# Graph attention layer, one core: weights and logits moved behind the selection copy, VectorE's small work redistributed over the slots, and two pairs of instructions merged

## Chip, core and metric

One core of a Trainium2 chip runs the whole program. The metric is the device time of one execution in microseconds, the median of the runs. TensorE is the matmul engine, VectorE (DVE in profiles), ScalarE (ACT) and GpSimd (POOL) are the others, and SyncE (SP) issues DMAs. They run their own instruction streams in order and wait for one another on semaphores.

## What is computed

A graph attention layer over 12,500 nodes of 256 features and 200,000 edges sorted by receiver, with 8 heads of 32, a residual and a layer norm:

```python
sent = nodes[senders] @ Wi + bi          # (edges, 8, 32)
recv = nodes[receivers] @ Wj + bj
x = mish(sent + recv)                    # z * tanh(softplus(z))
logits = einsum('ehk,k->eh', x, a_w) + a_b
maxs = segment_max(logits, receivers)
unnorm = exp(logits - maxs[receivers])
weights = unnorm / segment_sum(unnorm, receivers)[receivers]
out = segment_sum(sent * weights[:, :, None], receivers)
return layernorm(x_in + out)
```

Everything is float32. Mish is formed as z (1 - 2/(1 + (1 + e^z)^2)): an exponential, a cut at 1e9, a square of (e + 1), Ln of (that + 1), a second exponential of its negative, and `(e - 0.5) * z` with the factor -2 in the score weights.

## The kernel before

A first part (to some 230 us) projects the nodes to "sent" and "received" rows in DRAM and makes tables. The change doesn't touch it. The main part walks over 107 **windows** of at most 128 receiving nodes and 15 tiles of 128 edges each. A window is worked in 4 **groups** of tiles (4, 4, 4 and 3 tiles, `width`), and each engine's program is written out as a sequence of **slots**, `slot(i, g)`, one for each window i and group g. Within a slot an engine works on groups of several windows at once. `behind(i, g, lag)` gives the group `lag` slots back (or ahead, where lag is negative), and `i.shift(-3)` is the window three back. The order of the statements in `slot` is the engine's order: nothing else schedules it. `iterations` writes eleven windows out at the start and some more at the end, and in between a hardware loop whose body holds 4 windows, so every engine takes a branch once in 4 windows, behind slot 3.

What one group goes through:

- VectorE makes `sel` (edge to node selection, L1168), TensorE transposes it to PSUM (L926), ScalarE copies it to `selT` (L772, "selection copy"), two slots ahead of use.
- TensorE forms `z_ps` from the gathered sent rows (L890, transposed in) and `r_buf` times `selT` (L893), in two halves `hf` of the 256 features, each in its own PSUM bank. `z_ps` has two buffers (`par`), so slot g reuses what slot g - 2 used, and each half waits until the Mish product of its half has read it (`h_done`).
- ScalarE: first exponential (L758, both halves in one instruction), VectorE: cut (L1140), ScalarE: Square (L776) and Ln (L786). One slot later: second exponential (L753, one instruction per half) and VectorE's Mish product `mish` (L1113, one per half), which reads `z_ps` again.
- TensorE: scores (L905) two slots behind. Those of a window's first group also wait for `lt_done`, the copies named next.
- Once per window ScalarE copies `logit` (L739) and `tcol` (L744; node and edge indices of a window to come) out of PSUM, at the front of slot 2. VectorE scans `logit` forward and backward in slot 2 (L1200, L1201), TensorE carries the ends over tiles (L933, L934, waiting for `scan_done`), VectorE scans again in slot 3 (L1174, L1209) and takes `diff` (L1215). TensorE turns it (L944), and ScalarE makes the weights with two exponentials (L763, L764) in slot 0.
- VectorE multiplies the sent rows by the weights (L1182, "messages", `lag` 8), and TensorE sums them per node (L952, "output products", `lag` 10) into `acc_ps`. GpSimd's gathers (L658) refill the buffers.
- Per finished window, on VectorE: `den` (L1145, waits for the last output products), `rden` (L1150), `y` (L1187), `yx = y + x` (L1156), statistics (L1159) and aggregate (L1195), then ScalarE's Ln and Exp of the variance (L782, L790), four small refinements on VectorE (`refine_a` to `refine_d`, L1082 to L1097) and `scale_rows` (L1102). SyncE loads indices, steps, received rows and x, and stores `y_buf`, each behind its semaphore.

On VectorE, slot by slot before the change: slot 1 refinements, `den`, `rden`, `y`; slot 2 `scale_rows`, `yx` and the two first scans; slot 3 statistics, the second scans, aggregate, `dl`, `src_i`, `diff`. Every slot has the Mish product of the group before, the cut, `sel` and messages.

Of the kernel before, what the change touches and what calls it, by code (L numbers as in the profile page):

```python
# [8 lines left out]
ALU = mybir.AluOpType  # L9
ACT = mybir.ActivationFunctionType  # L10

P = 128
# [79 lines left out]
def gnn_program(nc, x, src, dst, wi, bi, wj, bj, aw, ab, out):  # L92
# [22 lines left out]
    with ctx:  # L115
# [587 lines left out]
        def _(act):  # L703
# [25 lines left out]
            def blocks_path():  # L729

                def slot(i, g):
# [3 lines left out]
                    if g == 2:  # L735
# [12 lines left out]
                    j, h = behind(i, g, 1)  # L748
                    if j.exists:
                        act.wait_ge(ln_done, j.count(GROUPS, h + 1))  # L750
                        w = width(h) * P
                        for hf in range(2):
                            act.activation(e_buf[:, 1 - par, hf, 0:w], e_buf[:, 1 - par, hf, 0:w], ACT.Exp,  # L753
                                           scale=-1.0).then_inc(r_done, 1)

                    if i.exists:
                        act.wait_ge(z_done, i.count(GROUPS, g + 1))
                        act.activation(e_buf[:, par, :, 0:cols], z_ps[:, par, :, 0:cols], ACT.Exp).then_inc(exp_done, 1)  # L758

# [8 lines left out]
                    j, h = behind(i, g, -2)  # L768
                    if j.exists:
                        act.wait_ge(selT_tr, j.count(GROUPS, h + 1))  # L770
                        w = width(h) * P
                        act.activation(selT[:, par, 0:w], selT_ps[:, 0:w], ACT.Copy).then_inc(selT_done, 1)  # L772
# [6 lines left out]
                    b = i.shift(-4)  # L779
                    if g == 0 and b.exists:  # L780
                        act.wait_ge(mv_done, b.count(1, 1))
                        act.activation(lnv[:, :], mv[:, 1:2], ACT.Ln, bias=eps_sb[:, 0:1]).then_inc(lnv_done, 1)  # L782
# [5 lines left out]
                    if g == 0 and b.exists:  # L788
                        act.wait_ge(lnv_done, b.count(1, 1))
                        act.activation(rs0[:, :], lnv[:, :], ACT.Exp, scale=-0.5).then_inc(rs0_done, 1)  # L790

# [39 lines left out]
        def _(pe):  # L831
# [41 lines left out]
            def blocks_path():  # L873

                def slot(i, g):
# [3 lines left out]
                    if i.exists:  # L879
# [18 lines left out]
                    if j.exists:  # L898
                        pe.wait_ge(h_done, j.count(2 * GROUPS, 2 * h + 2))
# [85 lines left out]
        def _(dve):  # L985
# [119 lines left out]
            def blocks_path():  # L1105

                def mish(j, h, par, hf):

                    w = width(h) * P
                    if hf == 0 and j.positive(GROUPS, h - 1):  # L1110
                        dve.wait_ge(score_done, j.count(GROUPS, h - 1))
                    dve.wait_ge(r_done, j.count(2 * GROUPS, 2 * h + hf + 1))
                    dve.scalar_tensor_tensor(h_buf[:, par, hf, 0:w], e_buf[:, par, hf, 0:w], 0.5, z_ps[:, par, hf, 0:w],  # L1113
                                             ALU.subtract, ALU.mult).then_inc(h_done, 1)

                def slot(i, g):
# [17 lines left out]
                    j, h = behind(i, g, 1)  # L1134
                    if j.exists:
# [242 lines left out]
```

## Time and profile before

| | before |
|---|---|
| median of 3 runs | 2521.05 us (2517.63 to 2523.34) |
| the profiled execution | 2523.52 us, of which the span is 2521.9 us |
| TensorE (PE) busy | 2320.3 us, 92% of the span |
| VectorE (DVE) busy | 2125.9 us, 84% |
| ScalarE (ACT) busy | 2049.1 us, 81% |
| GpSimd (POOL) busy | 1723.1 us, 68% |
| mean granted TensorE clock | 0.978 of full speed |
| chain that ended last, by engine | PE 30%, DVE 25%, ACT 23%, issue 18% |

"Busy" is the time in which an engine had an instruction under way. Instructions of VectorE and ScalarE overlap by a little under 0.1 us when they follow each other directly, so it is starts that measure a sequence, not lengths. The chain follows each step back to what released it; "issue" is time in which the engine waited for nothing that the profile shows. In timelines, several instructions of the same line are merged into one row with their count (x2, x16).

### The profile page before, as it was taken

The numbers are of one execution on the slowest core, as the hardware profiler recorded it, in microseconds if no ns is written. First come the engines' busy times: TensorE is split into PE (matmuls) and PEld (weight loads), VectorE is DVE, ScalarE is ACT, GpSimd is POOL, SyncE is SP. The second block draws the span as 40 slices with busy tenths as digits, with TensorE's granted clock in tenths as the row PEclk, the third lists the DMA queues.
The fourth block names the chain that finished last, engine by engine and source line by source line (L and its number), as shares of the span: only waits on it lengthen the run. The fifth ranks groups of instructions, "written<-read, shape, count | busy, mean of one in ns | idle before, by whom it ended". The sixth has DMA issues, their size and how long they took to land.

```text
span 2521.9 us, 61235 instructions
## 1 busy us (share of the span) xinstructions
PE 2320.3 (92%) x17807; PEld 1784.8 (71%) x17807; DVE 2125.9 (84%) x5603; ACT 2049.1 (81%) x3408; POOL 1723.1 (68%) x1829
## 2 busy tenths in 40 slices
PE   3997899999999999999999999999999999999997
PEld 2775677777777777777777777777777777777775
DVE  4786699888888888888888888888888888888887
ACT  1343989888888888888888889888888888888894
POOL 3566777776777767767776677677667776777770
PEclk8998999999999999999999999999999999999999
DMA  6886444444344444434444444344444444444440
GB/s 182 280 297 227 125 129 131 130 126 118 113 127 117 118 117 127 116 116 120 125 117 114 118 124 122 115 118 123 119 118 118 125 118 116 121 124 118 129 116 24
DMA packets 167573, 330.18 MB, mean 131 GB/s; under 512 B 46331, under 2 KB 92001, under 8 KB 167378
## 3 DMA queue, kind: packets, MB, share of 16 engines
q0 software_dynamic: 90208, 252.28, 34.1%
q1 hardware_dynamic: 77202, 76.35, 10.1%
q14 instruction: 137, 1.12, 0.1%
q8 instruction: 26, 0.43, 0.1%
HBM read 273.42 MB, written 56.64 MB: 131 GB/s over the span
## 4 chain that ended last, share of the span: by engine, by line
PE 30%; DVE 25%; ACT 23%; issue 18%; DMA 2%; DVEq 1%; POOL 0%; SPq 0%; POOLq 0%; ACTq 0%
PE pm L952 9%; ACT e_buf L776 8%; DVE s_buf L1182 5%; ACT e_buf L753 5%; ACT e_buf L786 5%; DVE h_buf L1113 4%; DVE e_buf L1140 4%; PE z_ps L893 4%; PE z_ps L890 3%; DVE sel L1168 3%; PE z_ps L850 3%; PE pm L926 3%; PE pm L905 3%; ACT selT L772 2%; DVE yx L1156 1%
## 5 line engine op out<-in xcount | busy, mean ns | idle before, releaser
L658 POOL DMA_INDIRECT s_buf<-sent_rows,src_i x1605 | 1603.0, 999 | 630.4 <-issue 468.1
L952 PE MATMUL pm<-s_buf,sel 128*128 128x264 f32 x3210 | 817.0, 398 | 4.0 <-DVE y L1187 4.0
L1113 DVE SCALAR_TENSOR_TENSOR h_buf<-e_buf,z_ps 128x512 f32<-128x512 f32 (+1 forms) x856 | 538.4, 651 | 250.0 <-ACT e_buf L753 177.6
L952 PEld LDWEIGHTS pm<-s_buf,sel 128*128 128x128 f32 x3210 | 598.7, 197 | 88.2 <-DVE s_buf L1182 4.8
L893 PE MATMUL z_ps<-selT,r_buf 128*128 128x512 f32 (+1 forms) x1712 | 584.8, 423 | 0.0
L776 ACT ACTIVATE e_buf<-e_buf 128x1024 f32<-128x1024 f32 (+1 forms) x428 | 431.2, 1007 | 150.6 <-DVE e_buf L1140 140.0
L890 PE MATMUL z_ps<-ident,s_buf 128*128 128x128 f32 x3210 | 495.6, 274 | 25.7 <-DVE h_buf L1113 13.6
L890 PEld LDWEIGHTS z_ps<-ident,s_buf 128*128 128x128 f32 x3210 | 400.5, 141 | 138.6 <-DVE h_buf L1113 34.0
L1182 DVE TENSOR_TENSOR s_buf<-s_buf,pm 128x1024 f32<-128x1024 f32 (+1 forms) x428 | 487.2, 1138 | 1.6 <-ACT s_buf L764 1.6
L753 ACT ACTIVATE e_buf<-e_buf 128x512 f32<-128x512 f32 (+1 forms) x856 | 469.4, 597 | 6.9
L786 ACT ACTIVATE e_buf<-e_buf 128x1024 f32<-128x1024 f32 (+1 forms) x428 | 430.5, 1006 | 10.3
L758 ACT ACTIVATE e_buf<-z_ps 128x1024 f32<-128x1024 f32 (+1 forms) x428 | 410.7, 960 | 18.6 <-PE z_ps L893 18.4
L1168 DVE TENSOR_SCALAR sel<-node_col,dl 128x128 f32<-128x128 f32 x1605 | 357.2, 293 | 9.7 <-issue 9.7
L905 PE MATMUL pm<-h_buf,score_w 128*32 128x128 f32 x6420 | 277.2, 280 | 91.9 <-ACT tcol L744 89.6
L905 PEld LDWEIGHTS pm<-h_buf,score_w 128*32 128x32 f32 x6420 | 161.5, 109 | 242.4 <-ACT tcol L744 122.2
L1140 DVE TENSOR_SCALAR e_buf<-e_buf 128x1024 f32<-128x1024 f32 (+1 forms) x428 | 281.6, 658 | 23.8 <-ACT e_buf L758 22.3
L926 PE MATMUL pm<-ident,sel 128*128 128x128 f32 x1605 | 274.7, 292 | 0.8 <-ACT selT L772 0.8
L893 PEld LDWEIGHTS z_ps<-selT,r_buf 128*128 128x128 f32 x1712 | 259.9, 192 | 0.0
L772 ACT ACTIVATE selT<-pm 128x512 fp32r<-128x512 f32 (+1 forms) x428 | 243.7, 569 | 8.8 <-PE pm L926 8.5
L926 PEld LDWEIGHTS pm<-ident,sel 128*128 128x128 f32 x1605 | 171.1, 142 | 70.6 <-issue 66.1
L850 PE MATMUL z_ps<-w_part,xT_part 128*128 128x512 f32 x588 | 164.7, 418 | 16.6 <-DVE xT_part L1051 16.3
L850 PEld LDWEIGHTS z_ps<-w_part,xT_part 128*128 128x128 f32 x588 | 105.9, 194 | 42.4 <-DVE xT_part L1051 20.8
(108 smaller groups left out, 1510.0 us busy)
## 6 DMA issues: line engine op xcount, KB each, us to landing
r_buf<-received_rows SPq DMA_DIRECT2D x107, 256.0 KB
s_buf<-sent_rows,src_i POOLq DMA_INDIRECT x1605
received_rows<-rhl POOLq DMA_DIRECT2D x98, 256.0 KB, 3.3
x_buf<-in_x_dram SPq DMA_DIRECT2D x106, 128.0 KB
out_dram<-y_buf SPq DMA_DIRECT2D x106, 128.0 KB
sent_rows<-sr POOLq DMA_DIRECT2D x98, 128.0 KB, 3.1
xt<-in_x_dram SPq DMA_DIRECT2D x97, 128.0 KB, 3.5
sel<-dst_padded POOLq DMA_DIRECT2D x3, 781.5 KB, 6.2
```

Of the source, the lines that this page charges most:

```text
L658: pool.indirect_dma_start(out=s_buf[:, k, t, 0:D], out_offset=None, in_=s_dram, in_offset=bass.IndirectOffsetOnAxis(ap=src_i[:, k, t:t + 1 ...
L753: act.activation(e_buf[:, 1 - par, hf, 0:w], e_buf[:, 1 - par, hf, 0:w], ACT.Exp, scale=-1.0).then_inc(r_done, 1)
L776: act.activation(e_buf[:, par, :, 0:cols], e_buf[:, par, :, 0:cols], ACT.Square, bias=1.0).then_inc(sq_done, 1)
L786: act.activation(e_buf[:, par, :, 0:cols], e_buf[:, par, :, 0:cols], ACT.Ln, bias=1.0).then_inc(ln_done, 1)
L890: pe.matmul(z_ps[:, par, hf, t * P:(t + 1) * P], s_buf[:, k, g + GROUPS * t, f], ident[:, :], is_transpose=True, start=t == 0, stop=False)
L893: last = pe.matmul(z_ps[:, par, hf, 0:n * P], r_buf[:, k, part, f], selT[:, par, 0:n * P], start=False, stop=part == 1)
L905: last = pe.matmul(lt_ps[32 * t:32 * t + 32, :], score_w[:, h, hf, :], h_buf[:, par, hf, t * P:(t + 1) * P], start=h == 0 and hf == 0, sto ...
L926: last = pe.transpose(selT_ps[:, t * P:(t + 1) * P], sel[:, j.buf, h + GROUPS * t, :], ident[:, :])
L952: last = pe.matmul(acc_ps, sel[:, j.buf, t, :], s_buf[:, j.buf, t, :], start=t == 0, stop=h == GROUPS - 1 and t + GROUPS >= TILES)
L1113: dve.scalar_tensor_tensor(h_buf[:, par, hf, 0:w], e_buf[:, par, hf, 0:w], 0.5, z_ps[:, par, hf, 0:w], ALU.subtract, ALU.mult).then_inc(h_ ...
L1168: last = dve.tensor_scalar(sel[:, j.buf, t, :], node_col[:, :], dl[:, j.buf, t:t + 1], None, ALU.is_equal)
L1182: dve.tensor_tensor(sent, sent, weights[:, :, :, None].broadcast_to([P, width(h), HEADS, HD]), ALU.mult).then_inc(msg_done, 1)
```

## The change

ScalarE's slot: the second exponential (now one instruction over both halves) and the first one come first, then the selection copy. Behind it stand the copies of `logit` and `tcol`, now in slot 1 instead of slot 2, and the weights' two exponentials (slot 0). Variance Ln and Exp go from slot 0, window -4, to slot 3, window -3. VectorE: the Mish product is one instruction over both halves. The refinements and `scale_rows` stand in slot 0 (from 1 and 2), `y` stands ahead of the messages, `yx` in slot 1 (from 2), statistics and aggregate in slot 2 (from 3). TensorE waits, ahead of a z product, once for the whole Mish product of two groups back instead of once per half. `r_done` and `h_done` count one per group.

```diff
 # ScalarE, slot(i, g)
-                    if g == 2:
+                    j, h = behind(i, g, 1)
+                    if j.exists:
+                        act.wait_ge(ln_done, j.count(GROUPS, h + 1))
+                        w = width(h) * P
+                        act.activation(e_buf[:, 1 - par, :, 0:w], e_buf[:, 1 - par, :, 0:w], ACT.Exp,
+                                       scale=-1.0).then_inc(r_done, 1)
...
+                        act.activation(selT[:, par, 0:w], selT_ps[:, 0:w], ACT.Copy).then_inc(selT_done, 1)
+
+                    if g == 1:
                         b, m = i.shift(-1), i.shift(3)
                         if b.exists:
                             act.wait_ge(score_done, b.count(GROUPS, GROUPS))
...
-                        for hf in range(2):
-                            act.activation(e_buf[:, 1 - par, hf, 0:w], e_buf[:, 1 - par, hf, 0:w], ACT.Exp,
-                                           scale=-1.0).then_inc(r_done, 1)
...
-                        act.activation(selT[:, par, 0:w], selT_ps[:, 0:w], ACT.Copy).then_inc(selT_done, 1)
+                    b = i.shift(-3)
+                    if g == 3 and b.exists:
+                        act.wait_ge(mv_done, b.count(1, 1))
+                        act.activation(lnv[:, :], mv[:, 1:2], ACT.Ln, bias=eps_sb[:, 0:1]).then_inc(lnv_done, 1)
...
-                    b = i.shift(-4)
-                    if g == 0 and b.exists:
-                        act.wait_ge(mv_done, b.count(1, 1))
...
+                    if g == 3 and b.exists:
+                        act.wait_ge(lnv_done, b.count(1, 1))
+                        act.activation(rs0[:, :], lnv[:, :], ACT.Exp, scale=-0.5).then_inc(rs0_done, 1)
...
 # TensorE, slot(i, g)
+                        if i.positive(GROUPS, g - 1):
+                            pe.wait_ge(h_done, i.count(GROUPS, g - 1))
                         for hf in range(2):
-                            if i.positive(2 * GROUPS, 2 * (g - 2) + hf + 1):
-                                pe.wait_ge(h_done, i.count(2 * GROUPS, 2 * (g - 2) + hf + 1))
...
-                        pe.wait_ge(h_done, j.count(2 * GROUPS, 2 * h + 2))
+                        pe.wait_ge(h_done, j.count(GROUPS, h + 1))
...
 # VectorE, mish and slot(i, g)
-                    dve.scalar_tensor_tensor(h_buf[:, par, hf, 0:w], e_buf[:, par, hf, 0:w], 0.5, z_ps[:, par, hf, 0:w],
+                    dve.scalar_tensor_tensor(h_buf[:, par, :, 0:w], e_buf[:, par, :, 0:w], 0.5, z_ps[:, par, :, 0:w],
                                              ALU.subtract, ALU.mult).then_inc(h_done, 1)
...
-                        mish(j, h, 1 - par, 0)
-
-                    if g == 1 and fourth.exists:
+                        mish(j, h, 1 - par)
+
+                    if g == 0 and fourth.exists:
                         refine_a(fourth.count(1))
-                    if g == 2 and fourth.exists:
-                        dve.wait_ge(y_free, fourth.count(1, 1))
-                        scale_rows(fourth.buf, fourth.count(1))
-
-                    if g == 1 and fourth.exists:
+                    if g == 0 and fourth.exists:
                         refine_b(fourth.count(1))
-
-                    j, h = behind(i, g, 1)
-                    if j.exists:
-                        mish(j, h, 1 - par, 1)
...
-                    if g == 1 and fourth.exists:
+                    if g == 0 and fourth.exists:
                         refine_c(fourth.count(1))
...
                     if g == 2 and third.exists:
-                        dve.wait_ge(acc_read, third.count(1, 1))
-                        dve.wait_ge(x_in[third.buf], third.uses(16))
-                        if fourth.exists:
-                            dve.wait_ge(y_done, fourth.count(1, 1))
-                        dve.tensor_tensor(yx[:, :], y[:, :], x_buf[:, third.buf, :], ALU.add).then_inc(yx_done, 1)
-                    if g == 3 and third.exists:
                         dve.wait_ge(yx_done, third.count(1, 1))
                         dve.bn_stats(stats[:, :], yx[:, :]).then_inc(stats_done, 1)
...
+                    if g == 0 and fourth.exists:
+                        dve.wait_ge(y_free, fourth.count(1, 1))
+                        scale_rows(fourth.buf, fourth.count(1))
+                    if g == 1 and third.exists:
+                        dve.wait_ge(acc_read, third.count(1, 1))
+                        dve.wait_ge(x_in[third.buf], third.uses(16))
+                        if fourth.exists:
+                            dve.wait_ge(y_done, fourth.count(1, 1))
+                        dve.tensor_tensor(yx[:, :], y[:, :], x_buf[:, third.buf, :], ALU.add).then_inc(yx_done, 1)
+                    if g == 2 and third.exists:
                         dve.wait_ge(stats_done, third.count(1, 1))
                         dve.sem_inc(dve_passed, 1)
                         dve.bn_aggr(mv[:, :], stats[:, :]).then_inc(mv_done, 1)
```

In the part cut at the end, `y` (slot 1) and `refine_d` (now slot 0) move from behind the messages to in front of them, unchanged.

## Rows read from the trace of the kernel before

**Rows 1.** Stretch of one ordinary window: us, busy (x count) per engine, granted clock, DMA share, GB/s
```profile
1523.00:1543.30 20.30, 19.62 (x161) 15.26 (x160) 18.32 (x50) 18.40 (x31) 15.03 (x16) 1.00 0.44 125
```

**Rows 2.** Timeline, TensorE and its loader: start, length, line, tiles, [idle before <- releaser]
```profile
1519.97 0.30 PEld L933 LDWEIGHTS pm<-fwd,from_before 128*128 128x128 f32 x2 [0.36 <-DVE bwd L1201]
...
1534.59 0.65 PE L905 MATMUL pm<-h_buf,score_w 128*32 128x128 f32 x16 [0.55 <-ACT tcol L744]
...
1537.44 0.49 PE L890 MATMUL z_ps<-ident,s_buf 128*128 128x128 f32 x3
...
1540.25 0.30 PEld L933 LDWEIGHTS pm<-fwd,from_before 128*128 128x128 f32 x2 [0.37 <-DVE bwd L1201]
```

**Rows 3.** Timeline, ScalarE, the same window
```profile
1526.14 0.26 ACT L763 ACTIVATE pm<-pm 128x120 f32<-128x120 f32 x1 [0.81 <-PE pm L944]
...
1526.46 0.60 ACT L772 ACTIVATE selT<-pm 128x512 fp32r<-128x512 f32 x1
...
1526.94 1.07 ACT L776 ACTIVATE e_buf<-e_buf 128x1024 f32<-128x1024 f32 x1
...
1529.16 1.15 ACT L753 ACTIVATE e_buf<-e_buf 128x512 f32<-128x512 f32 x2
...
1532.05 1.06 ACT L776 ACTIVATE e_buf<-e_buf 128x1024 f32<-128x1024 f32 x1 [0.44 <-DVE e_buf L1140]
...
1534.43 1.15 ACT L753 ACTIVATE e_buf<-e_buf 128x512 f32<-128x512 f32 x2
...
1537.33 1.06 ACT L776 ACTIVATE e_buf<-e_buf 128x1024 f32<-128x1024 f32 x1 [0.36 <-DVE e_buf L1140]
...
1539.52 1.15 ACT L753 ACTIVATE e_buf<-e_buf 128x512 f32<-128x512 f32 x2
```

**Rows 4.** Timeline, VectorE, the same window
```profile
1529.83 0.69 DVE L1113 SCALAR_TENSOR_TENSOR h_buf<-e_buf,z_ps 128x512 f32<-128x512 f32 x1 [1.62 <-ACT e_buf L753]
...
1532.29 0.17 DVE L1145 TENSOR_SCALAR den<-pm 128x8 f32<-128x8 f32 x1 [0.28 <-PE pm L952]
...
1535.09 0.69 DVE L1113 SCALAR_TENSOR_TENSOR h_buf<-e_buf,z_ps 128x512 f32<-128x512 f32 x1
...
1535.69 0.41 DVE L1102 TENSOR_SCALAR y_buf<-yx,mv,rs 128x256 f32<-128x256 f32 x1
...
1536.62 0.68 DVE L1140 TENSOR_SCALAR e_buf<-e_buf 128x1024 f32<-128x1024 f32 x1
...
1537.22 0.42 DVE L1156 TENSOR_TENSOR yx<-y,x_buf 128x256 f32<-128x256 f32 x1
...
1539.80 0.39 DVE L1201 TENSOR_TENSOR_SCAN bwd<-pm,logit 128x128 f32<-128x128 f32 x1
```

**Rows 5.** Chain that ended last, whole span, its longest pieces: start, length, what
```profile
486.16 3.36 issue
...
1502.04 2.76 issue
...
1585.44 2.76 issue
...
2261.47 2.85 issue
```

**Rows 6.** Wait totals, whole span: who waited for what, us, times, longest
```profile
DVE h_buf L1113 <- issue: 65.1, 22, 3.4
```

**Rows 7.** Timeline, TensorE, in a loop window
```profile
1597.78 0.43 PE L905 MATMUL pm<-h_buf,score_w 128*32 128x128 f32 x8 [2.06 <-ACT tcol L744]
```

**Rows 8.** That stretch of the loop window, columns as in rows 1
```profile
1595.00:1600.00 5.00, 2.94 (x27) 2.04 (x26) 4.57 (x15) 4.73 (x8) 2.91 (x3) 0.81 0.66 184
```

**Rows 9.** Groups of instructions by form, 700 to 2400 us: count, busy us, mean ns
```profile
L1182 DVE TENSOR_TENSOR s_buf<-s_buf,pm 128x1024 f32<-128x1024 f32 x242 | 292.6, 1209 | 0.0
...
L1159 DVE BATCH_NORM_STATS2 stats<-yx 128x6 f32<-128x256 f32 x80 | 33.7, 421 | 0.0
...
L1092 DVE TENSOR_SCALAR nt<-nt 128x1 f32<-128x1 f32 x81 | 12.2, 151 | 0.0
```

More of the change, by code:

```diff
@@ L733, in slot @@
                     par, cols = g % 2, width(g) * P
-                    if g == 2:
+                    j, h = behind(i, g, 1)
[4 more added lines that the diff above has]
+                                       scale=-1.0).then_inc(r_done, 1)
+                    if i.exists:
+                        act.wait_ge(z_done, i.count(GROUPS, g + 1))
+                        act.activation(e_buf[:, par, :, 0:cols], z_ps[:, par, :, 0:cols], ACT.Exp).then_inc(exp_done, 1)
+                    j, h = behind(i, g, -2)
+                    if j.exists:
+                        act.wait_ge(selT_tr, j.count(GROUPS, h + 1))
+                        w = width(h) * P
+                        act.activation(selT[:, par, 0:w], selT_ps[:, 0:w], ACT.Copy).then_inc(selT_done, 1)
+                    if g == 1:
                         b, m = i.shift(-1), i.shift(3)
@@ L787, in slot @@
                                        bias=1.0).then_inc(ln_done, 1)
-                    if g == 0 and b.exists:
-                        act.wait_ge(lnv_done, b.count(1, 1))
-                        act.activation(rs0[:, :], lnv[:, :], ACT.Exp, scale=-0.5).then_inc(rs0_done, 1)
                 def body(i):
@@ L1105, in blocks_path, with mish @@
             def blocks_path():
-                def mish(j, h, par, hf):
+                def mish(j, h, par):
                     w = width(h) * P
-                    if hf == 0 and j.positive(GROUPS, h - 1):
+                    if j.positive(GROUPS, h - 1):
                         dve.wait_ge(score_done, j.count(GROUPS, h - 1))
-                    dve.wait_ge(r_done, j.count(2 * GROUPS, 2 * h + hf + 1))
-                    dve.scalar_tensor_tensor(h_buf[:, par, hf, 0:w], e_buf[:, par, hf, 0:w], 0.5, z_ps[:, par, hf, 0:w],
+                    dve.wait_ge(r_done, j.count(GROUPS, h + 1))
+                    dve.scalar_tensor_tensor(h_buf[:, par, :, 0:w], e_buf[:, par, :, 0:w], 0.5, z_ps[:, par, :, 0:w],
                                              ALU.subtract, ALU.mult).then_inc(h_done, 1)
@@ L1175, in slot @@
                                                ALU.add, ALU.max).then_inc(fwd2_done, 1)
+                    if g == 1 and third.exists:
+                        dve.wait_ge(rden_done, third.count(1, 1))
+                        dve.tensor_tensor(y[:, :].rearrange("p (h c) -> p h c", h=HEADS),
+                                          acc_ps[:, 0:D].rearrange("p (h c) -> p h c", h=HEADS),
+                                          rden[:, :, None].broadcast_to([P, HEADS, HD]), ALU.mult).then_inc(acc_read, 1)
+                    if g == 0 and fourth.exists:
+                        refine_d(fourth.count(1))
                     j, h = behind(i, g, 8)
@@ L1183, in slot @@
                                           ALU.mult).then_inc(msg_done, 1)
+                    if g == 0 and fourth.exists:
+                        dve.wait_ge(y_free, fourth.count(1, 1))
+                        scale_rows(fourth.buf, fourth.count(1))
                     if g == 1 and third.exists:
-                        dve.wait_ge(rden_done, third.count(1, 1))
-                        dve.tensor_tensor(y[:, :].rearrange("p (h c) -> p h c", h=HEADS),
-                                          acc_ps[:, 0:D].rearrange("p (h c) -> p h c", h=HEADS),
-                                          rden[:, :, None].broadcast_to([P, HEADS, HD]), ALU.mult).then_inc(acc_read, 1)
-                    if g == 1 and fourth.exists:
-                        refine_d(fourth.count(1))
-                    if g == 3 and third.exists:
+                        dve.wait_ge(acc_read, third.count(1, 1))
[4 more added lines that the diff above has]
+                    if g == 2 and third.exists:
                         dve.wait_ge(stats_done, third.count(1, 1))
```

12 lines of the change are left out of this document (removed).

## The prediction

> **What bounds the kernel now.** I read the stretches first: in an ordinary window of the steady part TensorE is busy 19.6 of 20.3 us, ScalarE 18.4, VectorE 18.3 [rows 1]. No engine has room of its own, so the order of hand-overs decides, and I turned to the chain of waits and then to the timelines of ScalarE, VectorE and TensorE. Below, "slot g" is a quarter of a window, and "exp2" is the second exponential (L753).
>
> The chain of an ordinary window closes on itself. TensorE's carry products start at 19.97 (I drop the leading 1500) and 20.28 us later again at 40.25 [rows 2]. Between them: 6.17 us of TensorE work to the weights' exponential at 26.14, then ScalarE by itself, 0.80 to the Square of slot 0, 2.22 to exp2 of slot 1 at 29.16, 5.27 to exp2 of slot 2 at 34.43 [rows 3]; 0.66 later VectorE's first Mish product at 35.09, 5.10 us of unbroken VectorE work to the end of the backward scan at 40.19 [rows 4], and 0.06 to the carry. 6.17 + 0.80 + 2.22 + 5.27 + 0.66 + 5.10 + 0.06 = 20.28. Call it **ring C**.
>
> A second ring lies 0.1 us beneath. From the carry at 19.97 TensorE works on to the last output product of slot 1, for which `den` waits until 32.29: 12.32 us [rows 2, 4]. VectorE then works from `den` to the first Mish product of slot 2: 2.80 us, of which I count 0.09 as waiting for exp2 (the product stands 0.66 behind it as in slot 1, where VectorE had been idle [rows 3, 4]; between 0 and 0.1). Then the same 5.10 and 0.06. 12.32 + 2.71 + 5.10 + 0.06 = 20.19: **ring B**.
>
> TensorE's own work is shorter than either: it idles 0.55 us ahead of the scores of slot 2, whose releaser is the copy of `tcol` on ScalarE, and its loader 0.37 us ahead of the carry, whose releaser is the backward scan [rows 2].
>
> Every fourth window comes the branch of the loop. VectorE then stands some 2.8 us; the chain shows it as a piece of "issue", 22 times between 486 and 2261, and the wait totals put it ahead of the Mish product [rows 5, 6]. Two of them that lie 83.40 us apart (1502.04, 1585.44) make the loop window 83.40 - 3 x 20.28 = 22.56. But the mean distance is (2261.47 - 486.16)/21 = 84.54. The other 1.14 us is the clock. In the loop window TensorE runs ahead of the stalled engines and stands 2.06 us ahead of the scores of slot 2; right behind, the granted clock falls to its lower level, 1.2 GHz (0.81 is the mean of a stretch that holds both levels) [rows 7, 8]. I find this in 17 of the 22 loop windows, never behind the 0.55 us waits of ordinary ones. Each costs 22 x 1.14/17 = 1.5 us.
>
> **The change, part by part.** Instructions overlap their follower by 0.08 to 0.09 us: a half Mish product is 0.69 long and the next starts 0.60 later [rows 4].
>
> *Exp2 whole.* The halves take 1.15 together; a whole in-place activation of 128x1024 takes 1.06 (the Square at 32.05 [rows 3]). I take 1.06; the other end is 1.25, two halves end to end. VectorE used to start 0.66 after exp2 began; now 1.06 + 0.06 = 1.12.
>
> *Mish whole.* Two halves occupy 1.20. The multiply of 128x1024 with one PSUM operand is 1.21 long [rows 9], 1.12 to its follower: 0.08 saved. The other end is two durations, 1.37. The Trainium skill ("VectorE: DVE Perf Modes", section on the errata with the fixed cost per instruction) puts (N+151)/0.96 ns on such an instruction, which saves 151/0.96 = 0.16 us per merge; by that each ring would be 0.08 shorter per window; no run here shows it yet.
>
> *VectorE, `den` to Mish of slot 2.* Out: two small refinements, 0.10 each (0.15 long [rows 9]). In: the residual add `yx`, 0.33 (37.22, 0.42 long [rows 4]). `den` and its reciprocal now stand next to each other; bounded by 0 and by 0.1 for the result to settle, I take 0.08. 2.71 - 0.20 + 0.33 + 0.08 = 2.92. The normalised `y` moves ahead of the messages, same sum.
>
> *VectorE, Mish of slot 2 to the scans.* Out: row scaling 0.33, `yx` 0.33, 0.08 of the merge. In: the statistics 0.34 (0.421 long [rows 9]) and the aggregate 0.10 (as a small product). 5.10 - 0.74 + 0.44 = 4.80. SP's store of a block is released earlier, its loads need nothing new: no cost. The scaling and refinements go to slot 0, where VectorE waits 1.62 us ahead of the Mish product that follows [rows 4]: hidden, and if that cover were gone they cost 0.33 + 0.2.
>
> *ScalarE.* Weights behind the selection copy: carry to Square of slot 0 loses the copy's 0.48 (it fills the 0.81 us wait ahead of them [rows 3]), so 0.80 becomes 0.32. Logits and `tcol` leave the front of slot 2, where they cost 5.27 - 2.89 - 2.19 = 0.19 (exp2 to Square as in slot 1, Square to exp2 as in slot 2 [rows 3]), and go behind the selection copy of slot 1, into the 0.44 us wait there. Variance Ln and Exp go to slot 3: 2.22 becomes 2.19.
>
> *The new series in a slot.* exp2, Mish, cut and Square now follow each other: 1.06 + 0.06 + 1.12 + 0.69 + 0.04 = 2.97 from exp2 to Square, now 2.89 and 2.90 in slots 1 and 2 [rows 3]. From Square to exp2 it is 2.19: slots 1 and 2 take 5.16 (now 5.27 and 5.09). The last group has 768 columns instead of 1024, which I put at 0.21 less per ScalarE pass, 0.27 per Mish product, 0.13 per cut (estimates by width). Slot 3, with the narrow cut, Square and Ln: 5.16 - 0.55 + 0.04 for the small Exp = 4.65. Slot 0, with narrow exp2 and Mish and two refinements that wait for each other, 0.29: 5.16 - 0.48 + 0.29 = 4.97. ScalarE and VectorE alone: 19.94 a window.
>
> *TensorE* now waits for whole products. In ring B's times the product of slot 2 is whole 12.32 + 2.92 + 1.21 = 16.45 us behind the carry; z of slot 3 starts 17.47 behind it now [rows 2], 16.9 without the `tcol` wait. That 0.45 is the least slack of the four: nothing. Its wait for `tcol` goes: the copies are due some 2 us before the scores of slot 2. What TensorE waits for next is the backward scan, 0.6 us ahead of the carry.
>
> **Sum.** Ring B: 12.32 + 2.92 + 4.80 + 0.06 = 20.10. Ring C: 1.12 + 4.80 + 0.06 + 6.17 + 0.32 + 2.19 + 5.16 = 19.82. So B binds: 0.18 a window, not the 0.46 that C gives. In the loop window the path goes from the stall through ScalarE and VectorE alone: slot 0 +0.21 (Mish -0.08, refinements +0.29), -0.03, slot 1 -0.11, slot 2 up to the scans +0.16 (1.12 + 4.80 against 0.66 + 5.10), from there to the branch -0.17 (statistics and aggregate out, 0.43; the later whole exp2 and Mish in): +0.06. Four windows: -0.54 + 0.06 = -0.48.
>
> The clock: in the loop window the 2.06 us wait breaks up. Counted from VectorE's restart, whole Mish products end at 1.0, 6.4 and 11.6 by the terms above; TensorE, with 4.4 to 4.9 us of work between, is free for the z that need them at 0.3, 5.4 and 11.3; the scans end at 15.1, TensorE is there at 14.3 (estimates). So it waits 0.7, 1.0, 0.3 and 0.8 us, and ahead of the scores of slot 2 for nothing. No piece is more than half of what stood before the falls, so I take it that the clock stays up: -1.14 per loop.
>
> 22 x (0.48 + 1.14) = 35.6, and some 20 windows outside the loop x 0.18 = 3.6: -39.2 us. The profiled execution took 2523.5 (span 2521.9, 1.6 around it); that gives 2484.3. The runs' median 2521.05 lies 2.5 below it, so 2482 for the median.
>
> **Rivals.**
> 1. *The clock still falls.* What speaks for it: I don't see what else than the long wait sets it off. Then TensorE's loss falls partly into its 0.8 us ahead of the carry; some 0.6 of 1.5 stays: 17 x 0.6 = 10, 2492. Chance 0.10.
> 2. *Logits wait in the new place*, since the scores of slot 1 and the transposed rows are only some 0.6 us old there; half of what is gained per window lost: 2500. Chance 0.07: the change then doesn't do what it says.
> 3. *The series is longer than sized* (slower). Place: exp2 to Square of every slot. Price d per slot: four windows (22.62 + 4d) + 3 x (19.94 + 4d) = 82.44 + 16d, which passes 84.54 at d = 0.13; the upper ends of the two merged instructions make d = 0.35. At d = 0.2: 85.64, 22 x 1.1 + 20 x 0.46 = 33 more, 2554. Against it: both shapes stand in the trace as other instructions. Chance 0.10.
> 4. *Nothing left*: VectorE's stretch is 0.2 us longer than sized (reciprocal, statistics) and the clock still falls: 2521. Chance 0.08.
> 5. *The loop's stall vanishes*, as VectorE's loop is 16 products and their waits shorter: 22 x (22.62 - 20.10) = 55 more, 2427. The Trainium skill ("Runtime: NRT & Kernel Launch", instruction fetch mechanics) says that a taken branch whose target is outside the two pages held forces a fetch of the page. By that rule a shorter body could escape it; 22 stalls of 22 branches agree that it doesn't now. Some 190 products and sums remain of 208, so chance 0.02.
>
> **Numbers.** Forecast 2482, chance 0.63. An error of 0.25 us per window, the size of ring B's unknowns and its lead over C, is 26 us: low 2456, and upward with rivals 1 and 2 high 2512. Left out: rivals 3, 4 and 5, 0.20. Faster than 0.2% (5 us, about what a measurement tells from no change) 0.63 + 0.10 + 0.07 + 0.02 = 0.82; same 0.08; slower 0.10.
>
> **What would show it.** Ordinary windows of 20.1 us; `den` still waiting for the output products and the carry for the backward scan; no wait for `tcol` ahead of the scores; Square 2.97 us behind exp2; loop stalls about 82.9 us apart, all alike, with the clock at its upper level throughout. Wrong if the merged instructions are longer than 1.06 and 1.21, if windows take 19.8 or 20.3, or if 84.5 stays between the stalls.

## The result and the profile after

The changed kernel takes **2432.91 us** (median, 2432.70 to 2433.22) beside 2522.2 us for the kernel before: ratio 0.9649, 95% interval 0.9632 to 0.9666. That is 89 us less where 39 were forecast. Below, "mean window" is the mean distance between starts of `y` on VectorE over some 70 windows between 800 and 2200 us, stalls included. Line numbers are those of the changed kernel: exp2 L739, Square L780, Mish product L1112, cut L1131, `den` L1136, backward scan L1196.

The page of the changed kernel: its head, busy times, the queue that carries instructions, and the chain by engine.

```profile
span 2431.4 us, 59390 instructions
...
PE 2279.8 (94%) x17807; PEld 1768.7 (73%) x17807; DVE 2108.2 (87%) x5175; ACT 2047.7 (84%) x2980; POOL 1716.2 (71%) x1829
...
q14 instruction: 26, 0.21, 0.0%
...
PE 45%; DVE 29%; ACT 12%; issue 11%; DMA 2%; DVEq 1%; POOL 1%; SPq 0%; POOLq 0%; ACTq 0%
```

The queue of instructions carries 26 packets; in the kernel before it was 137, of about 8 kB each. That is the first trace of what I had not forecast. Next, wait totals (engine, line, waited for: us, times, longest).

```profile
DVE h_buf L1112 <- ACT e_buf L739: 172.4, 227, 2.6
...
PE pm L932 <- DVE bwd L1196: 65.8, 106, 1.6
...
DVE den L1136 <- PE pm L951: 44.6, 107, 2.6
```

VectorE's 65.1 us of `issue` ahead of the Mish product [rows 6] have no successor: behind 156 us, none of the longest pieces of the chain is `issue`, where before there were 22 [rows 5]. TensorE no longer waits for `tcol` [rows 2]; the carry waits for the backward scan 0.6 us a window, as forecast. Next, one steady window, and the 5 us in which the kernel before had a clock fall [rows 1, 8] (columns as there):

```profile
1509.10:1529.18 20.08, 19.53 (x160) 15.23 (x160) 18.11 (x45) 18.46 (x27) 15.08 (x16) 1.00 0.43 126
1595.00:1600.00 5.00, 5.00 (x38) 3.76 (x36) 3.96 (x13) 4.76 (x8) 3.50 (x5) 1.00 0.29 92
```

The granted clock is 1.00 in both, so TensorE is at the upper level, 2.4 GHz; over the whole span the mean is 0.987, before it was 0.978. Now the timelines of that window, TensorE first, then VectorE, then ScalarE.

```profile
1509.10 0.38 PE L932 MATMUL pm<-fwd,from_before 128*128 128x1 f32 x2 [0.61 <-DVE bwd L1196]
...
1523.10 0.64 PE L904 MATMUL pm<-h_buf,score_w 128*32 128x128 f32 x16
...
1529.18 0.38 PE L932 MATMUL pm<-fwd,from_before 128*128 128x1 f32 x2 [0.55 <-DVE bwd L1196]
```

```profile
1521.40 0.17 DVE L1136 TENSOR_SCALAR den<-pm 128x8 f32<-128x8 f32 x1 [0.44 <-PE pm L951]
...
1523.93 0.42 DVE L1186 TENSOR_TENSOR yx<-y,x_buf 128x256 f32<-128x256 f32 x1
1524.33 1.22 DVE L1112 SCALAR_TENSOR_TENSOR h_buf<-e_buf,z_ps 128x1024 f32<-128x1024 f32 x1
...
1526.07 0.42 DVE L1144 BATCH_NORM_STATS2 stats<-yx 128x6 f32<-128x256 f32 x1
1526.41 0.87 DVE L1153 TENSOR_SCALAR sel<-node_col,dl 128x128 f32<-128x128 f32 x4
1527.20 1.21 DVE L1175 TENSOR_TENSOR s_buf<-s_buf,pm 128x1024 f32<-128x1024 f32 x1
1528.33 0.17 DVE L1190 BATCH_NORM_AGGREGATE mv<-stats 128x2 f32<-128x6 f32 x1
1528.42 0.39 DVE L1195 TENSOR_TENSOR_SCAN fwd<-pm,logit 128x128 f32<-128x128 f32 x1
1528.73 0.39 DVE L1196 TENSOR_TENSOR_SCAN bwd<-pm,logit 128x128 f32<-128x128 f32 x1
```

```profile
1512.94 0.84 ACT L739 ACTIVATE e_buf<-e_buf 128x768 f32<-128x768 f32 x1
...
1517.97 1.06 ACT L739 ACTIVATE e_buf<-e_buf 128x1024 f32<-128x1024 f32 x1
...
1520.06 0.49 ACT L750 ACTIVATE selT<-pm 128x384 fp32r<-128x384 f32 x1
1520.45 0.36 ACT L756 ACTIVATE logit<-pm,ab_sb 128x128 f32<-128x128 f32 x1
...
1523.17 1.06 ACT L739 ACTIVATE e_buf<-e_buf 128x1024 f32<-128x1024 f32 x1
...
1526.19 1.06 ACT L780 ACTIVATE e_buf<-e_buf 128x1024 f32<-128x1024 f32 x1 [0.56 <-DVE e_buf L1131]
...
1528.38 1.06 ACT L739 ACTIVATE e_buf<-e_buf 128x1024 f32<-128x1024 f32 x1
...
1533.02 0.85 ACT L739 ACTIVATE e_buf<-e_buf 128x768 f32<-128x768 f32 x1
```

Read them against **ring B**. Carry 1509.10 to `den` 1521.40: 12.30 us (forecast 12.32). `den` to the Mish product of slot 2: 2.93 (2.92). From there to the end of the backward scan, 1528.73 + 0.39: 4.79 (4.80). Carry to carry: 20.08 (20.10). Exp2 1523.17 to Square 1526.19: 3.02 (2.97), of which the hand-over from the end of exp2, 1524.23, to the Mish product is 0.10 (0.06). The series of ScalarE and VectorE alone, exp2 to exp2: 5.03, 5.20, 5.21, 4.64 = 20.08 (19.94). `yx` starts 0.40 before the Mish product where 0.33 would do, so ring B itself waits 0.07 for that series: the two run nearly level. This window is one of the shorter ones: they lie between 20.06 and 20.22, the mean window is 20.16, and the median distance from `yx` to that Mish product is 0.42.

### The profile page after: what moved, and what is told of

Its sections match the earlier page's. It is cut to its first block, busy times and chain, and to the rows that moved or that the text cites. A ratio compares the mean times of both kernels' runs of the same rounds, so it can differ in the third digit from the quotient of the medians.

```text
span 2431.4 us, 59390 instructions
## 1 busy us (share of the span) xinstructions
PE 2279.8 (94%) x17807; PEld 1768.7 (73%) x17807; DVE 2108.2 (87%) x5175; ACT 2047.7 (84%) x2980; POOL 1716.2 (71%) x1829
## 4 chain that ended last, share of the span: by engine, by line
PE 45%; DVE 29%; ACT 12%; issue 11%; DMA 2%; DVEq 1%; POOL 1%; SPq 0%; POOLq 0%; ACTq 0%
PE pm L951 17%; DVE s_buf L1175 7%; PE z_ps L892 6%; PE z_ps L889 6%; DVE sel L1153 5%; DVE e_buf L1131 5%; ACT e_buf L780 4%; ACT e_buf L789 4%; ACT e_buf L739 4%; PE pm L904 4%; PE pm L925 3%; PE z_ps L849 3%; DVE h_buf L1112 2%; PE pm L941 1%; PE pm L932 1%
## 5 line engine op out<-in xcount | busy, mean ns | idle before, releaser
L951 PE MATMUL pm<-s_buf,sel 128*128 128x264 f32 x3210 | 794.8, 390 | 2.1 <-DVE y L1164 2.1
L1112 DVE SCALAR_TENSOR_TENSOR h_buf<-e_buf,z_ps 128x1024 f32<-128x1024 f32 (+1 forms) x428 | 494.1, 1154 | 184.7 <-ACT e_buf L739 172.4
L951 PEld LDWEIGHTS pm<-s_buf,sel 128*128 128x128 f32 x3210 | 583.6, 192 | 80.3 <-issue 3.2
L780 ACT ACTIVATE e_buf<-e_buf 128x1024 f32<-128x1024 f32 (+1 forms) x428 | 430.6, 1006 | 146.3 <-DVE e_buf L1131 135.0
L739 ACT ACTIVATE e_buf<-e_buf 128x1024 f32<-128x1024 f32 (+1 forms) x428 | 430.1, 1005 | 13.6
L789 ACT ACTIVATE e_buf<-e_buf 128x1024 f32<-128x1024 f32 (+1 forms) x428 | 430.7, 1006 | 10.3
L1153 DVE TENSOR_SCALAR sel<-node_col,dl 128x128 f32<-128x128 f32 x1605 | 352.2, 294 | 0.0
L1131 DVE TENSOR_SCALAR e_buf<-e_buf 128x1024 f32<-128x1024 f32 (+1 forms) x428 | 282.3, 660 | 7.4 <-ACT e_buf L744 7.4
```

The source lines that it names most:

```text
L739: act.activation(e_buf[:, 1 - par, :, 0:w], e_buf[:, 1 - par, :, 0:w], ACT.Exp, scale=-1.0).then_inc(r_done, 1)
L780: act.activation(e_buf[:, par, :, 0:cols], e_buf[:, par, :, 0:cols], ACT.Square, bias=1.0).then_inc(sq_done, 1)
L789: act.activation(e_buf[:, par, :, 0:cols], e_buf[:, par, :, 0:cols], ACT.Ln, bias=1.0).then_inc(ln_done, 1)
L951: last = pe.matmul(acc_ps, sel[:, j.buf, t, :], s_buf[:, j.buf, t, :], start=t == 0, stop=h == GROUPS - 1 and t + GROUPS >= TILES)
L1112: dve.scalar_tensor_tensor(h_buf[:, par, :, 0:w], e_buf[:, par, :, 0:w], 0.5, z_ps[:, par, :, 0:w], ALU.subtract, ALU.mult).then_inc(h_don ...
L1153: last = dve.tensor_scalar(sel[:, j.buf, t, :], node_col[:, :], dl[:, j.buf, t:t + 1], None, ALU.is_equal)
```

## Experiments: where VectorE's loop lies

All ratios are to the kernel before, measured beside each run (medians of 2519.1 to 2523.6 us). A loop now takes 4 x 20.16 = 80.6 us where it took 84.54. First theory: the stop fell out because the body of VectorE's hardware loop, 271 instructions now and 302 before, is fetched without one. Is it its length, or where it lies? Counted in VectorE's instruction stream as built, the body lies at 569 to 871 before and 538 to 809 after. An instruction that only raises a semaphore nobody reads moves or lengthens it:

```diff
+for _ in range(N):                      # N = 97, 31 or 24
+    dve.sem_inc(dve_passed, 1)
 iterations(dve, body, ...)
```

```diff
+if g == 0 and not i.fixed:              # longer body: 8 in each of 4 windows
+    for _ in range(8):
+        dve.sem_inc(dve_passed, 1)
```

**The kernel before, moved by 97.**

> The kernel before with 97 counting instructions on VectorE ahead of its loop and nothing else: its loop body keeps its 302 instructions and only begins 97 instructions later in the stream. Theory 1 (the branch stalls because of where the body lies against the blocks in which instructions are fetched; 97 is 31 less modulo 128): the 2.8 us of issue ahead of the Mish product may go, and with them the clock drops; then some 22 x (84.5 - 81.1) = 75 us less, 2450. Rival, theory 2 (only the body's length counts, 302 against 271): stalls every 84.5 us as before, 2522 to 2530. Theory 3 (the merged instructions themselves end the stall, by shorter hand-overs): as theory 2.

2529.93 us, 1.0024 (1.0014 to 1.0033). 22 stalls, as before; 6 us more than the 2523.56 beside it. The 97 fillers show as one wait of 10.9 us where they run, once, ahead of the first window: 0.11 each.

**The changed kernel, moved by 31**, so that its body begins at 569 like that of before.

> The changed kernel with 31 counting instructions on VectorE ahead of its loop, so that the body of 271 instructions begins where that of the kernel before began. Theory 1: the stall may come back, 22 times some 2.5 us, 2485 to 2490. Theory 2: 2433 to 2436, no stall. Theory 3: the same as theory 2.

2496.34 us, 0.9895 (0.9879 to 0.9912): **the stall is back**. Wait totals, then the page's queue:

```profile
DVE h_buf L1112 <- issue: 63.9, 22, 3.5
```

```profile
q14 instruction: 136, 1.11, 0.1%
```

22 waits and 110 packets more than without: 5 a round. 63.4 us came with the 31 instructions, of which they themselves can be 31 x 0.11 = 3.5 at most.

**The changed kernel with a longer body**, 538 to 841.

> The changed kernel with 8 counting instructions behind slot 0 of each window of VectorE's loop, where VectorE waits 1.0 us: a body of 303 instructions that begins where the changed kernel's begins. Theory 2 (length): the stall comes back, 2485 to 2490. Theory 1 (place): depends on where the body's end falls; it ends where the shifted changed kernel's ends, within one instruction, so either both stall or the begin decides. Theory 3: no stall, 2433 to 2440 with the fillers' own time hidden.

2496.68 us, 0.9896 (0.9880 to 0.9913), 22 stalls, 64.5 us. With the begin unmoved, a later end does it as well.

**The kernel before, moved by 24**, body 593 to 895, not one instruction shorter.

> The kernel before with 24 counting instructions on VectorE ahead of its loop: the body of 302 instructions spans instructions 593 to 895 of VectorE's stream. Stalls so far at 569-871 and 666-968 (302 long), 569-840 (271), 538-841 (303), none at 538-809 (271). Theory 1 (instruction fetches come in blocks of 128, and the body may touch three of them but not four, with a block edge between 825 and 840): 593 to 895 touches three, so no stall and no clock drop, 22 x (84.54 - 81.12) = 75 us less: 2447, plus up to 3 for the fillers. Theory 2 (length: 302 is too long wherever it lies): 2522 to 2527.

2449.00 us, 0.9712 (0.9695 to 0.9728). The page's queue:

```profile
q14 instruction: 27, 0.22, 0.0%
```

No stall, no clock fall, mean window 20.28. **Twenty-four instructions that do nothing took 72 us off the old kernel**; of the change's 89 us all but 16 are this. Over the whole study: bodies at 569–871, 666–968, 569–840 and 538–841 stall; 538–809, 593–895, 593–880 and 593–872 don't. The last two positions are those of exp2_whole, with 287 instructions, and of the two dose runs, with 279 (all below). One picture fits all eight: fetched blocks of 128 instructions, with an edge between 825 and 840 (and every 128 up and down); a body that touches three blocks loops without fetching, one that touches four stops. The edge is only bracketed, and the block is not measured by itself: blocks of 64 with five held, and an edge between 830 and 840, fit all eight as well. Blocks of 256 with two held fit seven: 666–968 would touch two and yet stalls. Why 5 packets come a round stays open too. ScalarE and TensorE's matmuls show no wait on `issue` over 0.3 us in the loop, in the stalled kernels or the others.

## Experiments: the parts of the change

**Logits and weights moved on ScalarE alone**, the rest as before, body 593 to 895 (in short):

```diff
-if g == 2:  logit, tcol                 # ahead of the exponentials
 exp2 ; exp
 selT copy
+if g == 1:  logit, tcol
+weights                                 # were ahead of the selT copy
```

> As the placed kernel before, with only ScalarE's order changed: weights and logits behind the selection copy, logits in slot 1; halves and VectorE's order stay. Ring B (TensorE from the carry to den, VectorE from den to the scans) sits 0.09 beneath ring C, so the reasons behind the prediction give 20.19 in place of 20.28 a window, 10 us less than the placed kernel before. Rival: ring C was the only bound, 0.4 a window, 40 us less.

2431.11 us, 0.9640 (0.9624 to 0.9656), mean window 20.14. Beside before_placed that is 18 us less where I had expected 10: a window is 20.14 where ring B was counted at 20.19. The rival's 40 didn't come. On the page the chain is now 59% TensorE, 28% VectorE and 2% ScalarE, where it was 31, 24 and 25 in before_placed: ScalarE's part of ring C is out of it.

**All moves, no merges** (exp2, the Mish product and its wait in halves as before):

```diff
-                        mish(j, h, 1 - par)
+                        mish(j, h, 1 - par, 0)
+                        mish(j, h, 1 - par, 1)
```

> The changed kernel with the second exponential, the Mish product and the z wait in halves again, and 24 counting instructions ahead of VectorE's loop, placed as the placed kernel before. Ring B with 0.08 more per Mish product: the changed kernel's 20.08 (measured) less 0.07 of lead of the ScalarE-VectorE series plus 0.16: 20.17 a window, 2443. Rival (the halves' shorter series from exp2 to Square, 2.89 against 3.02, is what counts): 19.7, 2395.

2426.41 us, 0.9628 (0.9612 to 0.9644), mean window 20.12: 5 us less than with ScalarE's moves alone, which the overlapping intervals don't resolve. I had expected 2443, from 20.17 a window, by adding 0.08 for each of two Mish products, set against the shown window of 20.08 and not against the mean of 20.16. Only one of the two lies in ring B: here it is 12.30 + 2.87 + 4.91 + 0.05 = 20.13 (from the carry at 1505.04 to `den` at 1517.34, the Mish product at 1520.21, and the scans).

**The merges alone**, in the old order (in short; TensorE's z wait is whole too). Its body is 538 to 809, and it has no stall.

```diff
-for hf in range(2): exp2 and Mish over e_buf[:, hf]
+exp2 and Mish over e_buf[:, :]
```

> The kernel before with only the second exponential, the Mish product and the wait of TensorE's z whole; every order as before. VectorE's body has 271 instructions and begins where the changed kernel's begins. Theories 1 and 2: no stall; ordinary windows of ring C with 1.12 in place of 0.66 and 5.10 - 0.08: 20.28 + 0.4 = some 20.6 to 20.7 us; 22 loop windows without 2.3 and without clock drops: 2522 - 22 x 3.4 + 107 x 0.4 = 2490. Theory 3: the stall goes with the merge, the same number. If the stall stays: 2560.

2561.86 us, 1.0156 (1.0139 to 1.0173), mean window 21.38: 113 us slower than before_placed. I expected 2490, a plain miss. The Mish products on its VectorE timeline:

```profile
1502.59 0.95 DVE L1112 SCALAR_TENSOR_TENSOR h_buf<-e_buf,z_ps 128x768 f32<-128x768 f32 x1
...
1507.82 1.22 DVE L1112 SCALAR_TENSOR_TENSOR h_buf<-e_buf,z_ps 128x1024 f32<-128x1024 f32 x1 [1.77 <-PE pm L904]
...
1513.73 1.22 DVE L1112 SCALAR_TENSOR_TENSOR h_buf<-e_buf,z_ps 128x1024 f32<-128x1024 f32 x1 [0.92 <-ACT e_buf L752]
...
1519.25 1.22 DVE L1112 SCALAR_TENSOR_TENSOR h_buf<-e_buf,z_ps 128x1024 f32<-128x1024 f32 x1 [0.48 <-ACT e_buf L752]
...
1524.30 0.95 DVE L1112 SCALAR_TENSOR_TENSOR h_buf<-e_buf,z_ps 128x768 f32<-128x768 f32 x1 [0.26 <-issue]
```

Behind the narrow product the next one waits 1.77 us, here for scores; over the span such waits for scores are 94 and 155.4 us, and ahead of the scores TensorE waits for `tcol` 102 times, 117.4 us (58.3 in before_placed). The other products wait 0.48 to 0.92 us for a whole exp2. In halves, TensorE and VectorE could start on the first while ScalarE made the second; that this overlap is what was lost is read from these waits, and which of the three merged things (exp2, Mish product, z wait) costs how much in the old order was not run apart. So the merge costs 1.1 us a window in the old order; in the new one it costs 2432.9 − 2426.4 = 6 us, which the overlapping intervals hardly resolve. Taken in this order: ScalarE's moves −18, VectorE's −5, the merges +6, in sum the −16 between before_placed and the changed kernel; only the first is clear of the noise.

**The clock.** ScalarE's moves alone, with the body back at 569 to 871, so that it stalls:

> The kernel before with only ScalarE's order changed (weights and logits behind the selection copy), not placed, so that the loop's stall stays. By the prediction's reasoning TensorE's 2.06 us wait for the copies goes and the clock stays up: 22 loops x (84.54 - 83.0) plus 0.14 for each other window: 2485. Rival (the stall itself, not the wait ahead of the scores, brings the clock down): 2510.

2485.80 us, 0.9860 (0.9843 to 0.9876), as expected. The stretch behind a stall, where TensorE waits in pieces of some 0.9 us (0.97 at most over all rounds):

```profile
1488.00:1494.00 6.00, 5.01 (x40) 3.62 (x40) 5.74 (x18) 5.84 (x11) 3.89 (x4) 1.00 0.62 166
```

The granted clock stays 1.00, and so does its mean from 500 to 2240 us (0.98 in the kernel before). So the stall as such doesn't bring it down; with TensorE's 2.06 us ahead of the scores [rows 7] gone, the falls are gone. The kernel fast_stalled below goes further: TensorE stands up to 1.77 us behind its stalls, and the mean over those 1740 us is 1.00 too. The stall costs 54.7 us here (2485.8 − 2431.1); in the kernel before, stall and clock falls together 72. The falls are thus worth some 17 by difference, if the stall costs the same in both.

## Experiments: what binds now

**The scans ahead of statistics, selection and aggregate in slot 2**, merged as in the changed kernel. Statistics, selection and aggregate, 0.34 + 0.79 + 0.10 by their distances in the timeline above, leave ring B, and nothing leaves the series (in short):

```diff
 mish ; cut
-stats ; sel ; messages ; aggregate ; fwd/bwd scans
+messages ; fwd/bwd scans ; stats ; sel ; aggregate
```

> The changed kernel (merged instructions) with VectorE's slot 2 reordered: messages and the two scans ahead of statistics, selection and aggregate. The series exp2, Mish, cut, Square through all four slots measures 20.08 in the changed kernel, so if it binds next to ring B the window stays at 20.1 and the time at 2425 to 2433. Rival (ring B is the only bound, the merge costs nothing): 19.4 a window as with halves, 2350.

2433.44 us, 0.9657 (0.9641 to 0.9674), mean window 20.17: nothing gained. Its wait totals, beside those of the changed kernel above:

```profile
DVE h_buf L1112 <- ACT e_buf L739: 220.2, 346, 2.6
...
DVE den L1136 <- PE pm L951: 6.2, 4, 2.6
...
PE pm L932 <- DVE bwd L1179: 1.3, 2, 1.1
```

Both waits of ring B are gone, `den` for the output products (44.6 us) and the carry for the backward scan (65.8), while VectorE's waits for exp2 rise from 227 to 346. So ring B is open and the window is as long as ever: the series holds it.

**The same with halves.**

> As the kernel with moves alone and placed, and in slot 2 VectorE does the messages and the two scans ahead of statistics, selection and aggregate, so that the carry is released 1.2 us earlier. If ring B binds once the halves are back, it falls by 1.2 and TensorE's own work, 19.6 to 19.7, takes over: 0.45 a window less than moves alone, 2395. Rival (the ScalarE-VectorE series binds at 20.1 whatever the scans do): 2440.

2351.90 us, 0.9330 (0.9314 to 0.9345), mean window 19.39. I expected 2395. The four kernels cross the two edits:

| | scans late | scans early |
|---|---|---|
| whole exp2 and Mish | 2432.91 (changed kernel) | 2433.44 |
| halves | 2426.41 | **2351.90** |

Neither is worth more than 7 us alone; together they are worth 81. The series hides ring B and ring B hides the series. A window of it:

```profile
1501.10:1520.50 19.40, 19.11 (x160) 15.03 (x159) 18.38 (x51) 18.73 (x31) 15.07 (x15) 1.00 0.44 127
```

```profile
1501.33 0.28 PE L933 MATMUL pm<-fwd,from_before 128*128 128x1 f32 x2
...
1506.98 0.46 PE L942 MATMUL pm<-steps,rep 15*128 15x129 f32 x2 [0.29 <-DVE diff L1225]
...
1520.90 0.28 PE L933 MATMUL pm<-fwd,from_before 128*128 128x1 f32 x2
```

TensorE is busy 19.11 of 19.40 us and its carry waits for nothing: now it is the bound, with 0.29 us idle left, ahead of the products of L942, which wait for `diff`.

**Only exp2 whole**, Mish in halves, scans early:

```diff
-exp2 over e_buf[:, 0] ; exp2 over e_buf[:, 1]     # in short
+exp2 over e_buf[:, :]
```

> The fastest kernel so far (halves, early scans, placed) with the second exponential alone made whole; Mish products and the z waits stay in halves. If the length of the series exp2, Mish, cut, Square decides, it is 1.06 + 0.10 + 1.20 to the cut as against 0.66 + 1.20, and the time is that of the merged kernel, 2430 to 2440. Rival (TensorE's wait for the whole Mish product is what costs): 2352 to 2365.

2463.36 us, 0.9781 (0.9765 to 0.9798), mean window 20.46, against 2430 to 2440 expected. The rival's 2352 to 2365 fell: TensorE's z waits are in halves here, and the loss is there all the same. Its chain (start, length, what):

```profile
1500.43 0.70 DVE e_buf L1133
1501.15 1.07 ACT e_buf L780
1502.24 1.07 ACT e_buf L789
1503.33 1.07 ACT e_buf L739
...
1510.21 0.74 DVE e_buf L1133
1510.98 1.07 ACT e_buf L780
```

Cut, Square, Ln, exp2: the series binds, and on the page the chain is 40% ScalarE and 9% TensorE. One merged activation costs 111 us on this kernel, and merging the Mish product and the z wait too gives 30 back (2433.44). That is 0.29 a window, 0.07 a slot, near the 0.08 I had given the merged product. A merged exp2 lets VectorE start 1.16 us behind its beginning instead of 0.66 [rows 3, 4], four times a window; of these some 2 us 1.07 come through, as the kernel with halves was bound by TensorE.

**Small work added in slot 1 or slot 0** of the changed kernel, to measure ring B's slack. First four one-column memsets:

> The changed kernel with four one-column memsets on VectorE in slot 1 behind the residual add, inside ring B's VectorE stretch, and 35 counting instructions ahead of the loop so that no stall comes in. Ring B grows by 4 x 0.09 = 0.36, of which 0.07 is slack: 0.3 a window, 2433 + 3 + 32 = 2467. Rival (VectorE's stretch doesn't bind): 2436.

> The same four memsets in slot 0, where VectorE waits 1.0 us for exp2: hidden, 2436. If mere VectorE time counts wherever it stands: 2467.

2432.86 and 2433.31 us, ratios 0.9651 (0.9635 to 0.9668) and 0.9657 (0.9640 to 0.9673). Both are blank, and the trace says why:

```profile
1504.29 0.42 DVE L1187 TENSOR_TENSOR yx<-y,x_buf 128x256 f32<-128x256 f32 x1
1504.66 0.08 DVE L1190 MEMSET spare<- 128x1 f32 x4
1504.77 1.22 DVE L1113 SCALAR_TENSOR_TENSOR h_buf<-e_buf,z_ps 128x1024 f32<-128x1024 f32 x1
```

Four memsets of 59 ns lie in 0.08 us and end 0.03 ahead of the next product. That begins 0.10 behind the end of its exp2, as it does without them: they lie in the slack and delay nothing. The dose was too small. So two 128x128 products, 0.27 us together:

```diff
+for n in range(2):
+    dve.tensor_scalar(spare[:, n, :], node_col[:, :], 1.0, None, ALU.mult)
```

> The changed kernel with two 128x128 multiplications (0.2 us each) on VectorE in slot 1 behind the residual add, placed clear of the stall. Ring B grows by 0.4 and has 0.07 to 0.15 of slack: 0.25 to 0.33 a window, 2433 + 3 + 27 to 35 = 2463 to 2471. Rival (the ScalarE-VectorE series alone binds): 2436.

> The same two in slot 0, where VectorE waits 1.0 us: 2433 to 2437. If VectorE's time counts wherever it stands: 2475.

2450.74 us, 0.9732 (0.9716 to 0.9749), mean window 20.32; and 2439.47 us, 0.9679 (0.9663 to 0.9695), mean window 20.20. In slot 1, which lies in ring B, 0.16 of 0.27 arrive, less than I expected: the dose is smaller than the 0.4 I had put, and 0.11 was slack, the room that the timelines put at 0.07 in one window and 0.42 − 0.33 = 0.09 in the median. In slot 0 0.04 arrive; in us that is 6, with intervals that just overlap.

**The fastest kernel with the stall**, its body moved to 569 to 871:

> The fastest kernel without its 24 counting instructions, so that VectorE's loop body of 302 instructions begins at 569 as in the kernel before and touches a fourth block: the stall comes back, 22 times 2.9 less the slack of its series, some 2.4: 2400. If only the order of the work had removed it: 2350.

2449.09 us, 0.9721 (0.9705 to 0.9737): 97 us over the same work without the stall, where I expected 50. Wait totals:

```profile
DVE h_buf L1113 <- issue: 77.0, 22, 3.7
...
DVE e_buf L1133 <- issue: 23.2, 23, 1.3
```

There are two stops a round, 3.5 us and 1.0 us, together 100.2 us, and nearly all arrives at the end: where TensorE is otherwise busy throughout, nothing makes up for it. Other stalled kernels have a smaller second stop, too (in logits_stalled 22 of 9.2 us in all, ahead of `sel`). That this is why 97 arrive here and 55 to 63 elsewhere is argued from these rows, not isolated.

## Why the prediction was wrong

**The loop's stall: the failed step.** I wrote "22 x (0.48 + 1.14)" with the stall kept, and gave rival 5, "the loop's stall vanishes", a chance of 0.02 because "Some 190 products and sums remain of 208". Rival 5 is what happened, 2427 by its own sum against 2432.9: by the differences above, of the 89 us some 55 are the stall, 17 the clock, and 16 all that the change does with the order and the merges. The mistake was to judge by how much shorter the body is. Where it begins and ends decides: 24 more instructions ahead of the old loop took the stall away with no instruction less in it, and 31 ahead of the new one brought it back. The Trainium skill ("Runtime: NRT & Kernel Launch", instruction fetch mechanics) says that a taken branch to a target outside the pages held forces a fetch before execution goes on. The traces agree with that: the stops and the 110 packets come and go together. I could have counted the body's position and the packets, 110/22 = 5 a round, before I gave 2 in 100.

**The stalled loop window** was also sized short, so 2482 would have missed by 14 us even with the stall kept. after_shifted and after_longer are 83.4 us from stall to stall (82.9 forecast) and take 2496. In after_shifted the windows of a round run 22.4, 20.7, 20.1 and 20.2 from `y` to `y`: the one behind the loop window is longer than the 20.10 that I took for all three. The term from the scans to the branch, −0.17, also holds 0.26 for the later exp2 and Mish product that no row backs.

**The clock** went as forecast: no wait of 2 us ahead of the scores, no fall, in the changed kernel and in every variant that has ScalarE's moves. Its worth was some 17 us, not 25. Rival 1 fell. My reason, that no wait is more than half of 2 us, was stricter than needed: waits up to 1.77 us in fast_stalled didn't bring it down.

**Ring B** is right to 0.02 us in every piece of the window shown, 20.08 (20.10), but the mean window is 20.16: 0.12 us less than the 20.28 of before_placed, where 0.18 were forecast. **The series** was sized 0.14 too short: the hand-over from exp2 to the Mish product is 0.10 and not 0.06, exp2 to Square 3.02 and not 2.97. So it binds beside ring B. Rival 3 named this place; the size was 0.05 us a slot, where it needed 0.13 to make the kernel slower. **Merged lengths**: exp2 1.06 as taken; Mish 1.22 for 1.21, with 0.07 to 0.08 saved per product. By the Trainium skill ("VectorE: DVE Perf Modes", the errata on the fixed cost per instruction), which has (N+151)/0.96 ns for a float32 `tensor_tensor`, the saving would be 0.16. The lengths in the traces agree with it, 0.69 for a half [rows 4] and 1.22 for the whole; but instructions that follow each other directly overlap by 0.08, and starts show 0.07 to 0.08 saved (exp2_whole against merged_scans_early), half of it. **The logits** don't wait in their new place, 1520.45 follows the copy at 1520.06 without a pause: rival 2 fell. **The merges as such** I had priced by ring C and ring B only, and saw no loss; in the old order they cost 113 us, and in the new one they and the late scans together stand between 2432.9 and 2351.9.

## What to carry to other kernels

Before sizing a change to a hardware loop, count where each engine's body begins and ends in its instruction stream and look for instruction packets inside the loop; a few do-nothing instructions ahead of the loop, or a few fewer in it, may be worth more than the change: here 72 of 89 us. Compute every ring of hand-overs, also those just beneath the one that binds: here two edits worth 0 and 7 us alone gave 81 together. Merging two halves saved 0.08 us here on the engine that runs them and cost the next engine 0.5 us, half the instruction's length, where it was waiting for the first half.

## What the hardware showed that I had not expected

VectorE's stop at the loop's branch, 2.7 to 3.7 us with up to 1.3 us more shortly behind, depends on where the body lies: the same 302 instructions stall at 569–871 and don't at 593–895. The granted clock fell behind TensorE waits of some 2 us (2.06 in rows 7), in 17 of 22 rounds, but not behind waits up to 0.97 us (logits_stalled) and 1.77 us (fast_stalled) in kernels with the same stall. Four one-column memsets in a row take 0.08 us together.

Open: the size and the exact edge of the blocks; why the dose in slot 0 costs 6 us, if it does; and scans ahead of the messages weren't tried, since TensorE's carry writes the PSUM bank that the messages read.
